# A routed three-layer expert network: gates and sums of squares from feature-major x on TensorE, token rows loaded later, the first expert split early, and tables in bf16 with chunks innermost

## The chip, the core and the metric

One core of a Trainium2 chip runs the whole program. The metric is device time in microseconds (us) of one execution. The engines are PE (TensorE), DVE (VectorE), ACT (ScalarE), POOL (GpSimd) and SP (SyncE); each works through its own list of instructions in order, and they meet by semaphores.

## What is computed

x holds 4096 tokens of 256 features, cond one row of 64 numbers for each batch of 64 tokens. Each token goes to its 2 best of 8 experts, and the weighted sum of the experts' outputs goes through a quantised linear layer and is added to x:

```
var = mean(x * x);  xn = rms_w * (x * rsqrt(var + 1e-6))
gate = softmax(xn @ wg_W + wg_b + (cond @ gg_W + gg_b))        # 8 gates
cw   = the 2 largest gates of a token, the others 0
h1 = relu(x @ W1[e] + b1[e])       # 256 -> 512
h2 = relu(h1 @ W2[e] + b2[e])      # 512 -> 512
y  = sum_e cw[e] * (h2 @ W3[e] + b3[e])       # 512 -> 256
w_scale = mean(|w|); q_w = sign(w) * (|w| > w_scale / 2)
i_scale = max(|y|) / 127; q_y = clip(round(y / i_scale), -128, 127)
out = x + (q_y @ q_w.T) * w_scale * i_scale + bias
```

## The kernel before, in words

The program has four stages.

**Router.** x comes twice from memory: feature-major (xT, eight transfers of 512 tokens into x_feat) and token-major (x_tok), pair by pair on SP's queue, behind six small loads. PE multiplies each of 32 chunks of 128 tokens (stationary) with the scaled gate weights (8 moving columns) in fp32 (L1031). ACT squares the token rows and adds them up with an accumulator (L534), then takes a square root (L547). DVE scales the gates, finds the two largest of each token (L743 to L752), and from the ranks and totals that PE makes (L1041, L1042) works out a slot for each of the 8192 pairs of token and expert (L764 to L787). Every expert's slots are padded to tiles of 256 pairs.

**Tables.** To turn "pair has slot" into "slot has pair", DVE compares slot rows and slot tiles with counted numbers, which gives one-hot matrices (L797, L802), ACT and DVE scale the tile matrices by column and partition number, and PE multiplies them (L1058), in four halves: 0 and 1 for the pairs of the first expert of a token, 2 and 3 for the second. The first two give the rows of tile 0 (take_row, L824 to L826), and POOL gathers them (L449). The others are multiplied within tile 0 and give all of take_row and put_row (L860 to L871). Meanwhile DVE counts which expert each tile has and how many weight pieces must be ready at it (L836 to L852, tile_e and the pace tables). PE transposes gathered rows (L1097) once POOL has set extra, the number of tiles beyond the least, and DVE the pace tables. Between these, PE multiplies the identity with itself (keep_busy, L1017).

**Experts.** Every fp32 value is held as a rounded fp32r part and a rest, and a product is three fp32r matmuls (L1085, L1086, L1089; L1113 to L1115). A pass over a tile on PE: first layer, transposes of the next tile's rows, third layer of the tile before, second layer. ACT adds the bias and rounds (L600, L603), DVE makes the rest (L896). Expert weights are eight pieces (two fillings of four) of 1024 columns that ACT rounds (L543) and DVE splits (L902); those of expert 0 for tile 0 are split on POOL (L442). POOL gathers the rows for the tile after next (L474, L478) and scatters results (L494). POOL's gather for tile 2 and SP's load of expert 1 wait for put_ready, which DVE sets with the last step of put_row; the gather waits for take_ready too.

**Tail.** The two result rows of a token are weighted, added, quantised, multiplied and added to x.

Each engine's order is written out by hand; no scheduler moves anything.

## Time and profile before

| | us |
|---|---|
| median of 3 runs (575.27 to 578.82) | 577.7 |
| the profiled execution | 576.3 |
| its span | 574.4 |
| PE busy | 490.2 (85%) |
| DVE busy | 330.7 (58%) |
| ACT busy | 320.2 (56%) |
| POOL busy | 217.1 (38%) |

The times of the trace are counted from the start of the span. The first 105 us are the router, the tables and tile 0; from there to about 515 us TensorE runs tile after tile, and the rest is the tail. Busy shares are over the whole span and say little of a stage.

### The profile page before, as it was taken

To read this page: it belongs to the slowest core of one execution; us is meant where nothing else is said; L and a number is where in the kernel's file an instruction comes from. 1 tells how busy PE (TensorE), PEld (TensorE's weight loads), DVE (VectorE), ACT (ScalarE), POOL (GpSimd) and SP (SyncE) were. 2 spreads that over 40 slices of the span, in tenths; PEclk is the share of its full clock that TensorE was granted. 3 is DMA by queue.
4 is the path that set the end of the run, shared out by engine and by line. 5 is a ranking of instruction groups with operands and counts; after the bars stand their busy time and mean duration, and the time that the engine had idled before them with its cause. 6 is when DMAs were issued, how large, how long until landed. Compare 5 with 4: busy or idle time off the path is not lost.

```text
span 574.4 us, 13256 instructions
## 1 busy us (share of the span) xinstructions
PE 490.2 (85%) x3929; PEld 480.2 (84%) x3930; DVE 330.7 (58%) x475; ACT 320.2 (56%) x647; POOL 217.1 (38%) x353
## 2 busy tenths in 40 slices
PE   5960747999999999999999999999999999973163
PEld 5950747999999999999999999999999999973052
DVE  1149975647733674385346634763674663438995
ACT  2550835457644873675547555754874754538173
POOL 3024052334544445443454434544445453331300
...
DMA packets 28609, 58.35 MB, mean 102 GB/s; under 512 B 4016, under 2 KB 20784, under 8 KB 27440
## 3 DMA queue, kind: packets, MB, share of 16 engines
...
## 4 chain that ended last, share of the span: by engine, by line
PE 79%; DVE 14%; DMA 2%; issue 2%; SPq 1%; ACT 0%; DVEq 0%; ACTq 0%
PE bank L1085 18%; PE bank L1086 18%; PE bank L1089 18%; PE bank L1113 6%; PE bank L1115 6%; PE bank L1114 6%; PE bank L1031 4%; PE bank L1097 3%; DVE stage L959 2%; DVE amax L964 2%; DVE slot L995 1%; DMA slot<-in_xT 1%; DMA out<-slot 1%; DVE room L802 1%; SPq L339 1%
## 5 line engine op out<-in xcount | busy, mean ns | idle before, releaser
L600 ACT ACTIVATE bank<-bank,b_col 128x256 f32<-128x256 f32 x280 | 113.4, 444 | 150.3 <-PE bank L1089 133.4
L1085 PE MATMUL bank<-h1T_rounded,ring 128*128 128x256 f32 x560 | 140.2, 283 | 3.6 <-DVE h1T_rest L896 3.6
L1086 PE MATMUL bank<-h1T_rounded,ring 128*128 128x256 f32 x560 | 140.0, 283 | 0.0
L1085 PEld LDWEIGHTS bank<-h1T_rounded,ring 128*128 128x128 f32 x560 | 106.3, 190 | 3.9 <-issue 3.9
L1086 PEld LDWEIGHTS bank<-h1T_rounded,ring 128*128 128x128 f32 x560 | 106.3, 190 | 0.0
L896 DVE TENSOR_TENSOR h2T_rest<-bank,h2T_rounded 128x512 fp32r<-128x512 f32 x70 | 47.0, 687 | 100.9 <-ACT h2T_rounded L603 100.9
L494 POOL DMA_INDIRECT pair_rows<-y_both,put_now x70 | 76.8, 1098 | 56.0 <-DVE y_both L927 32.4
L1089 PE MATMUL bank<-h1T_rest,ring 128*128 128x256 f32 x560 | 89.7, 282 | 0.0
L1113 PE MATMUL bank<-ring,h2T_rounded 128*128 128x256 f32 (+1 forms) x280 | 82.5, 295 | 7.5 <-issue 7.5
L478 POOL DMA_INDIRECT rows<-in_x,take_now x72 | 71.3, 990 | 41.6 <-POOL take_now L474 29.4
L902 DVE TENSOR_TENSOR ring<-stage,ring x60 | 69.5, 1220 | 24.4 <-ACT ring L543 22.6
L1115 PE MATMUL bank<-ring,h2T_rest 128*128 128x256 f32 (+1 forms) x280 | 79.5, 284 | 0.0
L1114 PE MATMUL bank<-ring,h2T_rounded 128*128 128x256 f32 (+1 forms) x280 | 79.5, 284 | 0.0
L543 ACT ACTIVATE ring<-stage (+1 forms) x64 | 62.5, 1047 | 28.7 <-issue 25.1
L1089 PEld LDWEIGHTS bank<-h1T_rest,ring 128*128 128x128 f32 x560 | 76.6, 189 | 0.0
L1085 PE MATMUL bank<-xt_rounded,ring 128*128 128x256 f32 x280 | 74.2, 286 | 1.7 <-DVE xt_rest L918 1.7
L896 DVE TENSOR_TENSOR h1T_rest<-bank,h1T_rounded 128x512 fp32r<-128x512 f32 x70 | 48.2, 690 | 46.0 <-ACT h1T_rounded L603 45.9
L1086 PE MATMUL bank<-xt_rounded,ring 128*128 128x256 f32 x280 | 73.9, 286 | 0.0
L474 POOL COPY take_now<-take_row 128x1 int32 (+1 forms) x72 | 11.0, 184 | 153.6 <-PE bank L1097 145.3
L1113 PEld LDWEIGHTS bank<-ring,h2T_rounded 128*128 128x128 f32 x280 | 53.5, 191 | 9.4 <-issue 9.1
L1089 PE MATMUL bank<-xt_rest,ring 128*128 128x256 f32 x280 | 56.8, 285 | 0.0
L1085 PEld LDWEIGHTS bank<-xt_rounded,ring 128*128 128x128 f32 x280 | 53.8, 192 | 2.3 <-issue 2.3
...
## 6 DMA issues: line engine op xcount, KB each, us to landing
...
slot<-in_xT SPq DMA_DIRECT2D x8, 512.0 KB, 10.2
...
rows<-in_x,take_now POOLq DMA_INDIRECT x72
pair_rows<-y_both,put_now POOLq DMA_INDIRECT x70, 2.5
```

Source lines behind the costliest of these rows:

```text
L478: nc.gpsimd.indirect_dma_start(rows[h][:, :], None, x, bass.IndirectOffsetOnAxis(ap=take_now[h][:, 0:1].bitcast(U32), axis=0)).then_inc(ga ...
L494: nc.gpsimd.indirect_dma_start(pair_rows, bass.IndirectOffsetOnAxis(ap=put_now[h][:, 0:1].bitcast(U32), axis=0), y[h][:, :], None).then_in ...
L543: nc.scalar.activation(ring[:, bass.ds(side * SLOT + piece % EC * (2 * CH), CH)], raw_chunk(piece), ACT.Copy).then_inc(chunks_rounded, 1)
L600: last = nc.scalar.activation(part, part, ACT.Relu, bias=bias[:, bass.ds(e * MK + (2 * b + m), 1)])
L896: V.tensor_tensor(dst[1][:, col], psum[b][:, :], dst[0][:, col].bitcast(F32), ALU.subtract).then_inc(ready, 1)
L902: V.tensor_tensor(ring[:, bass.ds(at + CH, CH)], raw_chunk(piece), ring[:, bass.ds(at, CH)].bitcast(F32), ALU.subtract).then_inc(chunks_do ...
L1085: PE.matmul(dst, rounded, part, start=(k == 0), stop=False)
L1086: PE.matmul(dst, rest, part, start=False, stop=False)
L1089: last = PE.matmul(dst, rounded, src[1][:, k * TW:(k + 1) * TW], start=False, stop=(k == chunks - 1))
L1113: PE.matmul(dst, part[0], rounded, start=(k == 0), stop=False)
L1114: PE.matmul(dst, part[0], rest, start=False, stop=False)
L1115: last = PE.matmul(dst, part[1], rounded, start=False, stop=(k == MK - 1))
```

## The change

- **Router.** xT leads SP's queue alone; the small loads go to ACT's queue. PE now has the gate weights stationary (8 columns and a ninth that is zero) and 512 tokens moving, so that gates come out expert-major; ACT squares feature-major x (two halves, which DVE adds), ACT rounds the sums and DVE makes the rest, and PE adds them up over the partitions by a stationary operand that is one in the ninth column alone. ACT copies the nine rows out, and PE transposes them back to token-major. The square root's table is loaded at the start.
- **Token rows** are loaded once all gates are turned.
- **Expert 0's first four pieces** are rounded on ACT from group 6 on and split on DVE ahead of the mean, not on POOL after it. The second four are a fixed loop in tile 0.
- **Slots.** The copy of the totals, one product and two comparisons leave the chain or move behind the tables.
- **Tables.** Numbers and slots are bf16, the chunk index is the innermost one, the numbers are written out in full by POOL (2048 and 1408 a partition), and DVE makes all row and column matrices; ACT keeps the scaling by partition number. DVE waits for the first gather's issue before it goes on with half 2, and does half 3 and the pace tables behind the features of tile 0.
- **In tile 0**, take_row's remainder comes after the first layer's rest, and put_row after the second layer's.

```diff
-half = C * P // 2
+EX = E + 1
+squares = [slots[3][:, n * HK * TG:(n + 1) * HK * TG].rearrange("p (k t) -> p k t", k=HK) for n in range(2)]
+square_sums = [slots[3][:, (2 * HK + n) * TG:(2 * HK + n + 1) * TG] for n in range(2)]
+gateT = [slots[2][0:EX, n * TG:(n + 1) * TG] for n in range(2)]
+HC = C // 2
+HALF = (P + 3 * NU) * HC // 2
 onehot_r, onehot_t, is_in_tile = [], [], []
-for k in range(2):
-    onehot_r.append(slots[2 - k][:, 0:half].bitcast(BF16).rearrange("p (c r) -> p c r", c=C))
-    onehot_t.append(slots[2 - k][:, half:half + C * NU].bitcast(BF16)
-                    .rearrange("p (c v t) -> p c v t", c=C, v=2))
-    is_in_tile.append(slots[2 - k][:, half + C * NU:half + C * NU + C * NU // 2].bitcast(BF16)
-                      .rearrange("p (c t) -> p c t", c=C))
+for n in range(4):
+    words = slots[2 - n // 2][:, n % 2 * HALF:(n % 2 + 1) * HALF].bitcast(BF16)
+    onehot_r.append(words[:, 0:P * HC].rearrange("p (r c) -> p r c", c=HC))
+    onehot_t.append(words[:, P * HC:(P + 2 * NU) * HC].rearrange("p (v t c) -> p v t c", v=2, c=HC))
+    is_in_tile.append(words[:, (P + 2 * NU) * HC:(P + 3 * NU) * HC].rearrange("p (t c) -> p t c", c=HC))
+numbers = slots[2][:, 2 * HALF:2 * HALF + (P + NU) * HC // 2].bitcast(BF16)
+each_r = numbers[:, 0:P * HC].rearrange("p (r c) -> p r c", c=HC)
+each_t = numbers[:, P * HC:(P + NU) * HC].rearrange("p (t c) -> p t c", c=HC)
...
-    for dst, src in ((rms_sb[:, :], rms), (wg_sb[:, :, :], wg.rearrange("(k p) e -> p k e", p=P)),
-                     (condT_sb[:, :], condT), (gg_sb[:, :], gg), (wgb_sb[:, :], wgb.partition_broadcast(NB)),
-                     (ggb_sb[:, :], ggb.partition_broadcast(NB))):
-        sp.dma_start(dst, src).then_inc(small_in, 16)
     for g in range(NX):
         sp.dma_start(x_feat[:, :, g * TG:(g + 1) * TG],
                      xT[:, g * TG:(g + 1) * TG].rearrange("(k p) t -> p k t", p=P)).then_inc(feat_in[g], 16)
-        sp.dma_start(x_tok[:, g * GC * H:(g + 1) * GC * H].rearrange("p (c h) -> p c h", c=GC),
-                     x[g * TG:(g + 1) * TG, :].rearrange("(c p) h -> p c h", p=P)).then_inc(tok_in[g], 16)

     def load_expert(e, slot):
...
+    sp.wait_ge(gateT_turned, NX)
+    for g in range(NX):
+        sp.dma_start(x_tok[:, g * GC * H:(g + 1) * GC * H].rearrange("p (c h) -> p c h", c=GC),
+                     x[g * TG:(g + 1) * TG, :].rearrange("(c p) h -> p c h", p=P)).then_inc(tok_in, 16)
     sp.wait_ge(put_ready, 1)
...
-    step(count(count_r[:, :], [[1, P]]))
     step(count(count_t[:, :], [[1, NU]]))
     step(count(count_e[:, :], [[1, E]], base=-E))


     step(count(col_no[:, :].rearrange("p (k c) -> p k c", k=2), [[-1, 2], [1, C]], base=1))
+    step(count(each_r, [[1, P], [0, HC]]))
+    step(count(each_t, [[1, NU], [0, HC]]))
...
-    pool.wait_ge(chunks_rounded, EC)
-    for piece in range(EC):
-        at = piece * 2 * CH
-        nc.gpsimd.tensor_tensor(ring[:, at + CH:at + 2 * CH], raw_chunk(piece),
-                                ring[:, at:at + CH].bitcast(F32), ALU.subtract).then_inc(chunks_done, 1)
...
+        pool.sem_inc(first_issued, 1)
...
+    pool.wait_ge(tok_in, 16 * NX)
...
+    for dst, src in ((rms_sb[:, :], rms), (wg_sb[:, :, :], wg.rearrange("(k p) e -> p k e", p=P))):
+        act.dma_start(dst, src).then_inc(router_in, 16)
+    for dst, src in ((condT_sb[:, :], condT), (gg_sb[:, :], gg), (wgb_sb[:, :], wgb.partition_broadcast(NB)),
+                     (ggb_sb[:, :], ggb.partition_broadcast(NB))):
+        act.dma_start(dst, src).then_inc(small_in, 16)
...
-    for g in range(NX):
-        act.wait_ge(tok_in[g], 16)
-        for c in range(g * GC, (g + 1) * GC):
-            col = slice(c * H, (c + 1) * H)
-            last = nc.scalar.activation(squares[:, col], x_tok[:, col], ACT.Square, accum_out=sumsq[:, c:c + 1])
-        last.then_inc(squared, 1)
+    act.wait_ge(ident_ready, 1)
+    nc.scalar.activation(root[:, 0:1], ident[:, 0:1], ACT.Sqrt)
+
+    def round_chunk(piece, side):
+
+        nc.scalar.activation(ring[:, bass.ds(side * SLOT + piece % EC * (2 * CH), CH)],
+                             raw_chunk(piece), ACT.Copy).then_inc(chunks_rounded, 1)
+
+    def square_group(g):
+        act.wait_ge(feat_in[g], 16)
+        if g >= 2:
+            act.wait_ge(squares_added, g - 1)
+        nc.scalar.activation(squares[g % 2], x_feat[:, :, g * TG:(g + 1) * TG], ACT.Square
+                             ).then_inc(squares_done, 1)
+
+    def round_sums(g):
+        act.wait_ge(squares_added, g + 1)
+        if g >= 2:
+            act.wait_ge(gateT_done, g - 1)
+        nc.scalar.activation(sums_split[g % 2][0][:, :], square_sums[g % 2], ACT.Copy).then_inc(sums_rounded, 1)
+
+    def copy_gates(g):
+        act.wait_ge(gateT_done, g + 1)
+        if g >= 2:
+            act.wait_ge(gateT_turned, g - 1)
+        nc.scalar.activation(gateT[g % 2], p_gateT[g % 2][0:EX, :], ACT.Copy).then_inc(gateT_copied, 1)
+
+    for g in range(NX + 2):
+        if g < NX:
+            square_group(g)
+        if 1 <= g <= NX:
+            round_sums(g - 1)
+        if g >= 2:
+            copy_gates(g - 2)
+        if g >= NX - 2:
+            act.wait_ge(raw_ready, EC)
+            round_chunk(g - (NX - 2), 0)
...
-    def distances_of(first, count):
-        for c in range(last_part.start + first, last_part.start + first + count):
-            last = nc.scalar.activation(onehot_r[last_k][:, c, :], count_r[:, :], ACT.Square, scale=-1.0,
-                                        bias=slot_r[:, last_k, c:c + 1])
-        last.then_inc(distances, 1)
-
-    def tiles_times_partition(n):
-        k, part = halves[n]
+    for n in range(4):
         act.wait_ge(in_tile_ready, n + 1)
-        nc.scalar.activation(onehot_t[k][:, part, 1, :], is_in_tile[k][:, part, :], ACT.Copy,
-                             scale=part_no[:, k:k + 1]).then_inc(onehots_p, 1)
-
-    def tiles_times_column(n):
-        k, part = halves[n]
-        for c in range(part.start, part.stop):
-            last = nc.scalar.activation(onehot_t[k][:, c, 0, :], is_in_tile[k][:, c, :], ACT.Copy,
-                                        scale=float(c + 1 - k))
-        last.then_inc(columns_a, 1)
-
-    distances_of(0, 6)
-    tiles_times_partition(0)
-    tiles_times_column(0)
-    tiles_times_partition(1)
-    distances_of(6, C // 2 - 6)
-    act.wait_ge(distances, 2)
-    last_rows_at = onehot_r[last_k][:, last_part, :]
-    nc.scalar.activation(last_rows_at, last_rows_at, ACT.Relu, scale=-1.0, bias=one_e[:, 0:1]
-                         ).then_inc(last_rows, 1)
-    tiles_times_partition(2)
-    tiles_times_partition(3)
+        nc.scalar.activation(onehot_t[n][:, 1, :, :], is_in_tile[n], ACT.Copy,
+                             scale=part_no[:, n // 2:n // 2 + 1]).then_inc(onehots_p, 1)
...
+        if isinstance(tile, int) and n == 0:
+            act.wait_ge(tables_done, 2)
+            for piece in range(EC, FILL):
+                round_chunk(piece, 1)
+            return
...
+    def add_squares(g):
+        dve.wait_ge(squares_done, g + 1)
+        if g >= 2:
+            dve.wait_ge(sums_rounded, g - 1)
+            dve.wait_ge(sums_ready, g - 1)
+        V.tensor_tensor(square_sums[g % 2], squares[g % 2][:, 0, :], squares[g % 2][:, 1, :], ALU.add
+                        ).then_inc(squares_added, 1)
+
+    def rest_of_sums(g):
+        dve.wait_ge(sums_rounded, g + 1)
+        if g >= 2:
+            dve.wait_ge(gateT_done, g - 1)
+        rounded, rest = sums_split[g % 2]
+        V.tensor_tensor(rest[:, :], square_sums[g % 2], rounded[:, :].bitcast(F32), ALU.subtract
+                        ).then_inc(sums_ready, 1)
+
+    for g in range(NX + 1):
+        if g < NX:
+            add_squares(g)
+        if g >= 1:
+            rest_of_sums(g - 1)
+        if g == 2:
+            batch_gates()
+        elif g == 4:
+            output_weights()
+    for piece in range(EC):
+        dve.wait_ge(chunks_rounded, piece + 1)
+        split(piece, 0)
...
-    step(V.tensor_copy(tot[:, :].rearrange("p (e c) -> p e c", e=E),
-                       p_total[:, 0:CW].rearrange("p (c e) -> p e c", e=E)))
-    step(V.tensor_tensor_scan(incl[:, :], seg[:, :], tot[:, :], 0.0, ALU.mult, ALU.add))
+    step(V.tensor_tensor_scan(incl[:, :], seg[:, :], p_total[:, 0:CW], 0.0, ALU.mult, ALU.add))
...
+    step(V.tensor_tensor(slot_at[:, :], slot_at[:, :], chosen16[:, :], ALU.mult))
+    step(V.tensor_reduce(slot[:, 1, :], by_ce(slot_at[:, :]), AX.X, ALU.max))
+    step(V.tensor_reduce(slot[:, 0, :], by_ce(slot_at[:, :]), AX.X, ALU.add))
+    step(V.tensor_tensor(slot[:, 0, :], slot[:, 0, :], slot[:, 1, :], ALU.subtract))
...
+    def tiles_of(n):
+        V.tensor_tensor(is_in_tile[n], half(slot_t, n).unsqueeze(1).to_broadcast([P, NU, HC]), each_t,
+                        ALU.is_equal).then_inc(in_tile_ready, 1)
+
+    def columns_of(n):
+        dve.wait_ge(in_tile_ready, n + 1)
+        V.tensor_tensor(onehot_t[n][:, 0, :, :], is_in_tile[n],
+                        half(col_no.rearrange("p (k c) -> p k c", k=2), n).unsqueeze(1).to_broadcast([P, NU, HC]),
+                        ALU.mult).then_inc(columns_ready, 1)
+
+    def rows_of(n):
+        V.tensor_tensor(onehot_r[n], half(slot_r, n).unsqueeze(1).to_broadcast([P, P, HC]), each_r,
+                        ALU.is_equal).then_inc(rows_ready, 1)
+
+    tiles_of(0)
+    tiles_of(1)
+    columns_of(0)
+    rows_of(0)
+    columns_of(1)
+    rows_of(1)
...
+    dve.wait_ge(first_issued, 1)
+    tiles_of(2)
+    columns_of(2)
+    rows_of(2)
+
+    def pace_of_tiles():
+        past_te = past[:, :].rearrange("p (t e) -> p t e", t=NT)
+        ends = tile_end[:, 0:E - 1].unsqueeze(1).to_broadcast([P, NT, E - 1])
+        step(V.tensor_tensor(past_te, count_t[:, 0:NT].unsqueeze(2).to_broadcast([P, NT, E - 1]), ends, ALU.is_ge))
+        step(V.tensor_reduce(tile_x[:, :], past_te, AX.X, ALU.add))
+        V.tensor_copy(tile_e[:, :], tile_x[:, :])
+        step(V.tensor_tensor(pace[:, 1:NT], tile_x[:, 1:NT], tile_x[:, 0:NT - 1], ALU.add))
+        for dst, pieces in ((pace_i, FILL), (pace_w2, FILL - W3_PIECES), (pace_w1, FILL - W2_PIECES - W3_PIECES)):
+            last = V.tensor_scalar(dst[:, 1:NT], pace[:, 1:NT], float(EC), float(pieces), ALU.mult, ALU.add)
+        step(last)
+        dve.sem_inc(paced, 1)
...
+        if isinstance(tile, int) and n == 0:
+            all_rows()
+            for piece in range(EC, FILL):
+                dve.wait_ge(chunks_rounded, piece + 1)
+                split(piece, 1)
         if later(tile, n, 1):
             results(tile, n - 1)
         if not last:
-            split_some(tile, n)
+            if later(tile, n, 1):
+                split_some(tile, n)
             rest_of_hidden(tile, n, p_l2, h2T_rounded, h2T, h2T_ready)
+        if isinstance(tile, int) and n == 0:
+            results_rows()
         if isinstance(tile, int):
             weights_of_pairs(2 * n)
...
-    tiles_times_column(3)
-    all_rows()
-    results_rows()
+    tiles_of(3)
+    columns_of(3)
+    rows_of(3)
+    pace_of_tiles()
     turns(dve, turn)
...
-        for c in range(g * GC, (g + 1) * GC):
-            for k in range(HK):
-                PE.matmul(p_gate[:, c * E:(c + 1) * E], x_feat[:, k, c * P:(c + 1) * P], wgf[:, k, :],
-                          start=(k == 0), stop=(k == HK - 1))
+        if g >= 2:
+            pe.wait_ge(gateT_copied, g - 1)
+        for k in range(HK):
+            PE.matmul(p_gateT[g % 2][0:EX, :], wgf[:, k, 0:EX], x_feat[:, k, g * TG:(g + 1) * TG],
+                      start=(k == 0), stop=False)
+
+    def sums_by_expert(g):
+        pe.wait_ge(sums_ready, g + 1)
+        rounded, rest = sums_split[g % 2]
+        PE.matmul(p_gateT[g % 2][0:EX, :], ninth[:, :], rounded[:, :], start=False, stop=False)
+        PE.matmul(p_gateT[g % 2][0:EX, :], ninth[:, :], rest[:, :], start=False, stop=True).then_inc(gateT_done, 1)
+
+    def gates_by_token(g):
+        pe.wait_ge(gateT_copied, g + 1)
+        for c in range(GC):
+            at = (g * GC + c) * EX
+            last = PE.transpose(p_gate[:, at:at + EX], gateT[g % 2][:, c * P:(c + 1) * P], ident[0:EX, 0:EX])
+        last.then_inc(gateT_turned, 1)
...
+        for c in range(HC):
+            last = PE.matmul(p_table[n // 2][:, 0:2 * NU], onehot_r[n][:, :, c],
+                             onehot_t[n][:, :, :, c].rearrange("p v t -> p (v t)"),
+                             start=(n % 2 == 0 and c == 0), stop=(n % 2 == 1 and c == HC - 1))
...
-    keep_busy(17)
-
-
-    pe.wait_ge(paced, 1)
+    keep_busy(26)
```

How the change moves instructions, at three places.

DVE, from the split of tile 0's first-layer results on, before (h1T_rest and h2T_rest are the rests of the two layers, the ring rows the splits of weight pieces):

```order
L860 COPY stage<-bank 128x176
L861 TENSOR_TENSOR stage<-stage,bank 128x176
L862 SCALAR_TENSOR_TENSOR stage<-stage 128x88
L863 TENSOR_SCALAR take_row<-stage 128x84
L868 SCALAR_TENSOR_TENSOR stage<-stage 128x88
L869 TENSOR_TENSOR stage<-stage 128x88
L870 TENSOR_SCALAR stage<-stage 128x88
L871 SCALAR_TENSOR_TENSOR put_row<-stage 128x88
L896 TENSOR_TENSOR h1T_rest<-bank,h1T_rounded 128x512 x2
```

and now:

```order
L898 TENSOR_SCALAR take_row<-stage 128x84 [waits vec_step]
L697 TENSOR_TENSOR ring<-stage,ring 128x1024 [waits vec_step,chunks_rounded]
L697 TENSOR_TENSOR ring<-stage,ring 128x1024 [waits chunks_rounded] x3
L931 TENSOR_TENSOR h2T_rest<-bank,h2T_rounded 128x512 [waits h2T_rounded] x2
L903 SCALAR_TENSOR_TENSOR stage<-stage 128x88
L904 TENSOR_TENSOR stage<-stage 128x88 [waits vec_step]
L905 TENSOR_SCALAR stage<-stage 128x88 [waits vec_step]
L906 SCALAR_TENSOR_TENSOR put_row<-stage 128x88 [waits vec_step]
```

put_row came right behind take_row and ahead of the first layer's rest; now four weight pieces and both rests of the second layer stand between the two.

PE, one group of the router now (bank<-slot_50,gate_in are the gates, h1T and ninth the sums, ident the transposes; before, a group was 8 matmuls of 8 columns):

```order
L1072 MATMUL bank<-slot_50,gate_in 9x512 [waits gateT_copied,feat_in4]
L1072 MATMUL bank<-slot_50,gate_in 9x512
L1078 MATMUL bank<-h1T_rest,ninth 9x512 [waits sums_ready]
L1079 MATMUL bank<-h1T_rest,ninth 9x512
L1085 MATMUL bank<-ident,room 128x9 [waits gateT_copied]
L1085 MATMUL bank<-ident,room 128x9 x3
```

The gates of a group now wait for ACT's copy of the group two before.

ACT, from the last partition scalings on, now (room and slot_50 are the table matrices, prob the logits):

```order
L585 ACTIVATE room<-room,part_no 128x1408 [waits in_tile_ready] x2
L585 ACTIVATE slot_50<-slot_50,part_no 128x1408 [waits in_tile_ready] x2
L588 ACT_TABLE_LOAD
L588 ACTIVATE prob<-prob 128x256 [waits logits_ready]
L602 ACTIVATE bank<-bank,b_col 128x256 [waits l1_done,bias_in]
```

The order is as before, but the last scaling now waits for a comparison that DVE makes behind the features of tile 0.

## Rows read from the trace of the kernel before

**Rows 1.** The page, part 2: PE's busy tenths in 40 slices of the span.
```profile
PE   5960747999999999999999999999999999973163
```

**Rows 2.** Windows, PE: window, length, busy (count), granted clock, DMA share, GB/s.
```profile
95.00:98.00 3.00, 3.00 (x16) 0.50 0.98 415
70.00:72.00 2.00, 2.00 (x20) 1.00 0.03 8
```

**Rows 3.** Timeline of PE: start, duration, engine, line, operation, count, idle before.
```profile
15.95 20.63 PE L1031 MATMUL bank<-gate_in,slot 128*128 128x8 f32 x96
36.51 1.22 PE L1038 MATMUL bank<-is_first_sb,rows 64*128 64x256 f32 x2
...
59.09 4.21 PE L1017 MATMUL bank<-ident 128*128 128x128 f32 x18 [7.05 <-DVE small L787]
...
69.82 3.99 PE L1017 MATMUL bank<-ident 128*128 128x128 f32 x34
79.91 1.12 PE L1097 MATMUL bank<-ident,rows 128*128 128x128 f32 x4 [6.09 <-DVEq L853]
...
94.62 0.49 PE L1085 MATMUL bank<-h1T_rounded,ring 128*128 128x256 f32 x1 [3.64 <-DVE h1T_rest L896]
...
101.90 0.28 PE L1085 MATMUL bank<-xt_rounded,ring 128*128 128x256 f32 x1
...
104.75 0.60 PE L1097 MATMUL bank<-ident,rows 128*128 128x128 f32 x4
```

**Rows 4.** Timeline of DVE: router's chain, tables, put_row, splits.
```profile
16.70 0.49 DVE L720 TENSOR_SCALAR fw_pos<-fw_sb,thr 128x512 f32<-128x512 f32 x1
17.22 0.75 DVE L721 SCALAR_TENSOR_TENSOR fw_pos<-fw_sb,thr,fw_pos 128x512 f32<-128x512 f32 x1
...
37.83 0.42 DVE L737 TENSOR_TENSOR prob<-bank,small 128x256 f32<-128x256 f32 x1 [2.49 <-PE bank L1038]
...
40.57 1.99 DVE L747 TENSOR_TENSOR is_first_sb<-y_both,small 128x256 f32<-128x256 f32 x1
...
59.42 3.15 DVE L797 TENSOR_TENSOR room<-small,stage 128x1408 bf16<-128x1408 f32 x2
62.49 2.29 DVE L802 TENSOR_TENSOR room<-small,stage 128x2048 bf16<-128x2048 f32 x1
...
92.78 0.25 DVE L871 SCALAR_TENSOR_TENSOR put_row<-stage 128x88 int32<-128x88 f32 x1
...
97.54 4.63 DVE L902 TENSOR_TENSOR ring<-stage,ring  x4 [1.75 <-issue]
```

**Rows 5.** Timeline of ACT.
```profile
35.89 3.90 ACT L543 ACTIVATE ring<-stage 128x1024 fp32r<-128x1024 f32 x4 [1.82 <-SPq L351]
...
77.82 1.28 ACT L588 ACT_TABLE_LOAD   x1
...
85.78 0.81 ACT L600 ACTIVATE bank<-bank,b_col 128x256 f32<-128x256 f32 x2 [6.25 <-PE bank L1089]
86.62 0.60 ACT L603 ACTIVATE h1T_rounded<-bank 128x512 fp32r<-128x512 f32 x1
```

**Rows 6.** Timeline of POOL.
```profile
6.38 0.60 POOL L423 IOTA stage<- 128x88 f32 x1
39.87 9.86 POOL L442 TENSOR_TENSOR ring<-stage,ring 128x1024 fp32r<-128x1024 f32 x4 [32.89 <-ACT ring L543]
71.14 3.13 POOL L449 DMA_INDIRECT rows<-in_x,take_row  x1 [21.42 <-DVEq L827]
...
78.00 0.23 POOL L466 TENSOR_SCALAR extra<-scatters_f 128x1 int32<-128x1 f32 x1
...
95.60 0.95 POOL L478 DMA_INDIRECT rows<-in_x,take_now  x1 [0.30 <-issue]
```

**Rows 7.** Groups by line and form, POOL, 0 to 20 us.
```profile
L423 POOL IOTA stage<- 128x128 bf16 x1 | 0.2, 243 | 0.1
```

**Rows 8.** Transfers of xT (L341): time from issue to landing.
```profile
DMA to landing us min/median/max: 3.6/10.2/11.1
```

230 lines of the change are left out of this document (100 added, 130 removed).

## The prediction, made before the changed kernel was run

> **What bounds the kernel now.** I read the page's slices first, then the windows, then each engine's timeline up to 110 us. The page's PE digits are 9 from slice 8 to slice 35 [rows 1]: from 104.75 us, where the rows of tile 2 are transposed [rows 3], TensorE is the bound and no wait stands out. The change touches nothing there, nor in the tail. What is left is the ramp before it, about 105 us, where the engines wait for each other. In order of time: router passes on PE, of which 96 stand in one row of 20.63 us from 15.95 us, then the batch matmul to 37.73 us; the slot chain on DVE from 37.83 us until its end starts PE's fillers at 59.09 us; tables until the first transposes at 79.91 us; then tile 0, whose second layer starts at 94.62 us and ends at 101.90 us [rows 3, 4]. Every microsecond that the stream from 104.75 us starts earlier is one off the span.
>
> **Clock.** The granted clock is 0.50 (1.2 GHz) at 95 to 98 us and 1.00 (2.4 GHz) at 70 to 72 us [rows 2]. The same 128-column pass takes 4.21 us / 18 = 0.234 us at 59 us, and 3.99 / 34 = 0.117 us at 70 us [rows 3], so the lower level also ruled at 59 us, whatever the column says there.
>
> **1. Router on PE.** Removed: 128 passes of 8 columns at 20.63 / 96 = 0.215 us, 27.5 us. Added per group of 512 tokens: two fp32 matmuls (two passes each), two fp32r matmuls for the sums and four transposes. A 256-column fp32 pass takes 1.22 / 2, about 0.6 us with its tail, spaced 0.43 us at the low level [rows 3]; 512 columns are 0.85 us there and half at the high one. A group's gates thus cost 3.4 us low, 1.7 us high; its sums 0.85 or 0.43 us; its transposes, at 0.21 or 0.12 us each, 0.85 or 0.5 us. No row has a 9-column stationary operand, so low and high levels are my two ends. I take high after the first two groups: the passes at 59 us were followed by fast ones at 66 us, and here the columns stream without a break for 6.8 us.
> Group g+1 needs the copy of group g-1, which follows its sums: period 1.71 + 0.43 + 0.6 (copy, as the PSUM copy in [rows 5]) + 0.2 of handovers = 2.95 us. ACT has 1.0 + 0.6 + 0.6 = 2.2 us per group [rows 5], DVE 2 x 0.6 us; both lie beside PE.
> Start: xT now leads the queue. The quickest of its transfers landed 3.6 us after its issue [rows 8], so about 4.5 us; the others follow by 0.52 MB / 415 GB/s = 1.3 us [rows 2], all by 14 us and expert 0 by 19 us. ACT's eight DMA issues (about 0.5 us each) and a 1.28 us table load put its first square at 6.8 us. Gates 0 and 1 at the low level end near 11.3 us, sums 0 at 11.7 us, gates 2 start at 12.3 us, gates 7 at 12.3 + 5 x 2.95 = 27.1 us; the last transposes end near 32.2 us.
> Added on DVE: the four splits of expert 0, 4.63 / 4 = 1.16 us each [rows 4], after the last rest at 29.3 us and bounded by ACT's fourth rounding at 32.5 us: they end at 34.1 us, 1.9 us later than PE. Mean to multiply: 0.2 + 0.3 + 0.4 + 0.9 us; the 1.28 us table load is gone since the square root is loaded first. The multiply starts at 35.9 us, not 37.83 us: **gain 1.9**. These and the gains below are lead times against the kernel before, each with the one ahead of it inside.
> **A new wait:** POOL must make two tables of 2048 and 1408 numbers before consts_ready, for which DVE waits at group 2. An IOTA of 128 numbers takes 0.243 us [rows 7], one of 88 in pairs 0.60 us [rows 6]. Slopes: 0.9 ns a number, or 6.8 ns. The first gives 3.1 us, the second 23.5 us. The patterns here have 16 in a row, nearer to the 128; with 8 ns per row, as the pairs show, 1.7 us more. I take 5 us: ready at 12 us, as DVE gets there.
>
> **2. Slot chain on DVE.** POOL's four splits ran 9.86 us from 39.87 us [rows 6]. Meanwhile four of DVE's 256-element instructions took 1.99 to 2.45 us (one stands), 8.87 us together, against 0.42 us each before and after [rows 4]: 8.87 - 1.68 = 7.2 us. That goes with the splits. Also gone from the chain: the PSUM copy of totals (0.46), two comparisons moved back (0.92, but the matmul of ranks behind chosen16 is now waited for, +0.4), and of four product and sum instructions one (0.2). Sum 8.2 us: 21.2 becomes 13.0, slots at 48.9 us, against 59.1 us: **gain 10.2 in all**, the 1.9 included.
> The Trainium skill, GPSIMD Engine Reference, section 1, says that POOL shares its SBUF interfaces with DVE instructions of two SBUF inputs. By that rule, the trace agrees at 40 to 50 us; it speaks against what follows, since the table instructions run beside POOL's scalars and the second gather.
>
> **3. Tables.** Before: 1.54 us for 1408 elements, 2.2 us for 2048 [rows 4]. Now all operands are 2-byte and dense. No row shows that form. A float32 TENSOR_SCALAR of 512 takes 0.49 us where a SCALAR_TENSOR_TENSOR of 512, with two inputs, takes 0.75 us [rows 4], so the engine has forms at about twice the rate. Ends: unchanged price or half. I take half (0.8 and 1.13 us), since nothing of 4 bytes or with a repeated last element is left. Six instructions before the second table: 5.5 us; at the old price 10.6 us.
> The Trainium skill, VectorE: DVE Perf Modes, section on the tier table, gives tensor_tensor twice the rate for bf16 in SBUF, and 1224 ns for 2048 elements. By that rule the six would be about 6.0 us.
> PE warms from 48.9 for 4.2 us, runs table 0, eight fillers, table 1: 1.2 + 1.9 + 1.3 us, done at 57.2 us. Four small DVE steps, 0.9 us: first indices at 58.1 us. DVE now stays quiet for both issues: 1.0 us each instead of 3.13 us [rows 6] and 0.3 between, to 60.6 us. Landing takes 2 us, POOL's scalars to extra 2.6 to 3.1 us (before, 75.66 to 78.23 us [rows 6]): PE starts at 63.7 us, not 79.91 us: **gain 16.2**. Fillers (52 passes, 6.0 us) bridge to it, so layer 1 runs at the high level, 2.9 us instead of 5.2 us.
>
> **4. Tile 0.** After the split features (65.8 us) DVE does tables 3 (2.7 us) and the shortened pace (2.0 us) to 70.5 us. Exp comes later than before: its input tile is ready at 66.2, then one ACT scaling (1.5 us), the table load (1.28 us [rows 5]) and Exp itself (0.4 us) to 69.5 us, and only then ACT's first bias, due at 67 us. What cover hid the table load is gone: 2.5 us lost. ACT's halves (0.81 + 0.60 us each [rows 5]) end at 71.0 and 72.4 us, DVE's rest at 73.2 us; layer 2 starts at 73.3 us instead of 94.62 us. It takes 5.75 us at the high level instead of 7.3 us: ends 79.05, not 101.90 us: **gain 22.8**.
>
> **5. What is late next.** put_row is now written after the four splits and both rests of layer 2; POOL's next gather waits for it, and PE transposes those rows before anything else. Splits 75.9 to 80.5 us, rests to 81.9 us, four steps: put_ready 83.0 us. Before, it came at 93.03 us, 11.7 us ahead of need [rows 3, 4]. From it to the end of the second issue took 3.5 us [rows 6]: 86.6 us, and landing about 2 us, with expert 1's 2 MB released by the same semaphore: 88.7 us. PE is free at 81.95 us: **6.8 us lost**. It starts again low, as it did after its wait at 94.62 us, whose passes ran at 0.50 until 98 us [rows 2, 3]: about 3.5 us at half speed, **1.8 us lost**. Net 104.75 - 88.7 - 1.8 = 14.2 us.
>
> **Sum.** On the profiled execution 576.3 (span 574.4) - 14.2 = 562.1; the median of the three runs is 1.4 higher, so **563.5 us**.
>
> **Rivals.**
> *PE stays low through the router.* Period 3.4 + 0.85 + 0.85 = 5.1 us; the last transposes end at 46 us, mean at 46.2 instead of 34.1: 12.1 us lost, 575.6 us. For: 8-column passes stayed at 0.215 us for 28 us. Against: those streamed 8 columns, these 512. Chance 0.18.
> *Tables at the old price.* 5.1 us before the first gather, part of it again at tables 3: 569 us. Chance 0.12.
> *POOL's numbers at 6.8 ns.* consts_ready at 30.3 us; DVE, in order, stops at group 2, and 5.5 periods follow: mean at 50 us, 15.9 us lost, 579.4 us, slower than before. It decides from 6 ns a number on. Against: the 128-number row. Chance 0.05.
> *The gather is not late* (DVE gets its steps in before PE needs rows): 8.6 us better, 555 us. Against: the order written in the program. Chance 0.08.
> My forecast: 0.57.
>
> **Numbers.** Leaving out 555 and 579.4 and the ends of 575.6: range 556 to 574 us. A measurement here tells about 1%, 5.8 us. Faster by more: forecast, gather, old price, and a third of the first rival's spread, 0.80. Same 0.16, slower 0.04.
>
> **What would show it.** Router matmuls at 0.43 us a pass; slot chain without a 2 us instruction; table instructions at 0.8 and 1.1 us; first rows transposed near 64 us; a PE gap of about 7 us near 82 us, put_row ahead of it. Wrong if PE passes stay at 0.85 us, or if no gap comes.

## The result

The change made the kernel slower: 587.08 us (median of 4 runs, 586.56 to 588.24) against 576.49 us for the kernel before in the same comparison, a ratio of 1.018 [1.014, 1.022] (the brackets are a 95% interval, here and below): certainly slower, and by about 2%. The forecast was 563.5 us in a range of 556 to 574. The profiled execution took 587.34 us with a span of 585.3 us, where the sum expected a span of 560.2.

The page of the changed kernel, its parts 1 and 2:

```profile
PE 507.9 (87%) x3899; PEld 470.0 (80%) x3900; DVE 329.1 (56%) x498; ACT 312.1 (53%) x574; POOL 208.3 (36%) x350
...
PE   4852989499999999999999999999999999973272
PEclk9985686789999999999999999999999999996678
```

The digits are 9 from slice 8 on, as in [rows 1]: the stream behind the ramp is as it was. The span grew by 10.9 us and the rows of tile 2 are transposed 10.4 us later (115.16 us against 104.75 us in [rows 3]), so all of the loss lies ahead of that instruction, where the prediction put the place to look. Timeline of PE up to there (start, duration, engine, line, operation, count, idle time before):

```profile
10.24 5.91 PE L1072 MATMUL bank<-slot,gate_in 128*9 128x512 f32 x8 [6.95 <-DVEq L721]
...
17.48 1.88 PE L1072 MATMUL bank<-slot,gate_in 128*9 128x512 f32 x4 [0.56 <-ACT room L564]
...
20.69 1.88 PE L1072 MATMUL bank<-slot,gate_in 128*9 128x512 f32 x4 [0.42 <-ACT room L564]
...
55.16 4.21 PE L1058 MATMUL bank<-ident 128*128 128x128 f32 x18 [5.90 <-DVEq L836]
59.16 5.37 PE L1118 MATMUL bank<-room 128*128 128x176 bf16 x16
64.35 3.59 PE L1058 MATMUL bank<-ident 128*128 128x128 f32 x16
67.74 5.37 PE L1118 MATMUL bank<-room 128*128 128x176 bf16 x16
72.93 7.60 PE L1058 MATMUL bank<-ident 128*128 128x128 f32 x52
80.37 0.60 PE L1163 MATMUL bank<-ident,rows 128*128 128x128 f32 x4
...
85.60 10.58 PE L1118 MATMUL bank<-slot 128*128 128x176 bf16 x32
96.01 1.03 PE L1163 MATMUL bank<-ident,rows 128*128 128x128 f32 x4
...
115.16 1.11 PE L1163 MATMUL bank<-ident,rows 128*128 128x128 f32 x4 [8.10 <-DMA rows<-in_x,take_now]
```

The rows that matter are those of L1118, the table matmuls. They take 5.37 + 5.37 + 10.58 = 21.3 us for 64 instructions, back to back and with no idle time in front, so a busy share does not betray them. Against the forecast, step by step (us; each line is the time from the milestone above it):

| stretch ends with | before, at | forecast, at | after, at | forecast step | after step | lost |
|---|---|---|---|---|---|---|
| first operation behind the router | – | 34.1 | 40.25 | 34.1 | 40.25 | 6.2 |
| slots, PE's fillers start | 59.1 | 48.9 | 55.1 | 14.8 | 14.9 | 0.1 |
| indices of the first gather | 70.8 | 58.1 | 74.0 | 9.2 | 18.9 | 9.7 |
| first rows transposed | 79.9 | 63.7 | 80.4 | 5.6 | 6.4 | 0.8 |
| layer 2 of tile 0 ends | 101.9 | 79.05 | 104.1 | 15.4 | 23.7 | 8.3 |
| rows of tile 2 transposed | 104.75 | 88.7 | 115.2 | 9.6 | 11.1 | 1.5 |

The sum of the last column is 26.5 us (from unrounded values). Behind the last line the forecast had put another 1.8 us for the low clock, and only 0.5 us came, net, against the kernel before (10.9 of span less 10.4 of start): 26.5 + 0.5 - 1.8 is the missing 25.1 us of span. Two lines hold two thirds of it, and both contain table matmuls; the third is the start. The rest of the chain came as forecast, and these are the parts to look at on DVE (timeline of DVE, changed kernel):

```profile
6.64 3.49 DVE L720 TENSOR_SCALAR gate_in<-gate_in,y_both 128x8 f32<-128x8 f32 x2 [4.26 <-DMA gate_in<-in_wg]
...
57.62 1.22 DVE L850 TENSOR_TENSOR room<-small,room 128x2048 bf16<-128x2048 bf16 x1
58.75 0.88 DVE L845 TENSOR_TENSOR room<-room,y_both 128x1408 bf16<-128x1408 bf16 x1
...
73.22 0.36 DVE L868 COPY stage<-bank 128x4 f32<-128x4 f32 x2 [11.32 <-PE bank L1118]
...
107.14 0.25 DVE L906 SCALAR_TENSOR_TENSOR put_row<-stage 128x88 int32<-128x88 f32 x1
```

DVE builds a table at the new price (1.22 us against 2.29 us in [rows 4]) and is then idle for 11.32 us until PE has added the tables up: the gain of the bf16 tables lies in front of a wait that has grown by more. The first row is the start: two instructions of 8 elements in 3.49 us, and PE's first matmul waits for them.

The kernel before was measured anew beside each group of experiments: its medians were 576.57 us beside experiment 1, 575.74 us beside 2, 4 and the first kernel of 5, and 575.44 us beside the rest. Times from different groups are thus comparable to about 1 us.

### The profile page after: what moved, and what is told of

Read it like the earlier page. It is cut to its first block, busy times and chain, and to the rows that moved or that the text cites. A ratio compares the mean times of both kernels' runs of the same rounds, so it can differ in the third digit from the quotient of the medians.

```text
span 585.3 us, 13075 instructions
## 1 busy us (share of the span) xinstructions
PE 507.9 (87%) x3899; PEld 470.0 (80%) x3900; DVE 329.1 (56%) x498; ACT 312.1 (53%) x574; POOL 208.3 (36%) x350
## 4 chain that ended last, share of the span: by engine, by line
PE 82%; DVE 7%; DMA 5%; issue 2%; ACT 2%; POOLq 1%; POOL 0%; DVEq 0%; ACTq 0%; SPq 0%
PE bank L1151 17%; PE bank L1152 17%; PE bank L1155 17%; PE bank L1178 6%; PE bank L1180 6%; PE bank L1179 6%; PE bank L1118 4%; PE bank L1163 3%; PE bank L1072 3%; PE bank L1058 3%; DMA out<-slot 1%; DVE slot L1033 1%; DMA rows<-in_x,take_now 1%; DMA stage<-pair_rows 1%; DMA gate_in<-in_wg 1%
## 5 line engine op out<-in xcount | busy, mean ns | idle before, releaser
L498 POOL DMA_INDIRECT pair_rows<-y_both,put_now x70 | 75.6, 1081 | 56.8 <-DVE y_both L956 30.9
L1178 PE MATMUL bank<-ring,h2T_rounded 128*128 128x256 f32 (+1 forms) x280 | 83.6, 299 | 6.4 <-issue 6.4
L697 DVE TENSOR_TENSOR ring<-stage,ring (+1 forms) x64 | 74.2, 1220 | 21.9 <-ACT ring L544 21.7
L1180 PE MATMUL bank<-ring,h2T_rest 128*128 128x256 f32 (+1 forms) x280 | 80.4, 287 | 0.0
L1179 PE MATMUL bank<-ring,h2T_rounded 128*128 128x256 f32 (+1 forms) x280 | 80.4, 287 | 0.0
L1151 PE MATMUL bank<-xt_rounded,ring 128*128 128x256 f32 x280 | 72.8, 282 | 1.8 <-DVE xt_rest L947 1.7
L1152 PE MATMUL bank<-xt_rounded,ring 128*128 128x256 f32 x280 | 72.7, 282 | 0.0
L478 POOL COPY take_now<-take_row 128x1 int32 (+1 forms) x72 | 10.9, 182 | 164.9 <-PE bank L1163 142.4
L1178 PEld LDWEIGHTS bank<-ring,h2T_rounded 128*128 128x128 f32 x280 | 54.6, 195 | 8.3 <-issue 8.0
L1179 PEld LDWEIGHTS bank<-ring,h2T_rounded 128*128 128x128 f32 x280 | 54.7, 195 | 0.0
```

The costliest lines, as they stand in the source:

```text
L498: nc.gpsimd.indirect_dma_start(pair_rows, bass.IndirectOffsetOnAxis(ap=put_now[h][:, 0:1].bitcast(U32), axis=0), y[h][:, :], None).then_in ...
L697: V.tensor_tensor(ring[:, bass.ds(at + CH, CH)], raw_chunk(piece), ring[:, bass.ds(at, CH)].bitcast(F32), ALU.subtract).then_inc(chunks_do ...
L1151: PE.matmul(dst, rounded, part, start=(k == 0), stop=False)
L1152: PE.matmul(dst, rest, part, start=False, stop=False)
L1178: PE.matmul(dst, part[0], rounded, start=(k == 0), stop=False)
L1179: PE.matmul(dst, part[0], rest, start=False, stop=False)
```

## The experiments

**1. How far apart PE reads its columns.** The theory after reading the trace: the moving operand of a table matmul now steps 32 bytes from column to column (16 bf16 chunks stand innermost) where it stepped 2 before. The rival: something else made these matmuls slow, such as the clock. With only the layout changed, K chunks stand innermost and the other 16/K blocks outermost, so that PE's step is 2K bytes. The edit (the same for the tile part, with its own K):

```diff
-onehot_r.append(words[:, 0:P * HC].rearrange("p (r c) -> p r c", c=HC))
+onehot_r.append(words[:, 0:P * HC].rearrange("p (o r i) -> p o r i", r=P, i=KR))
...
-last = PE.matmul(p_table[n // 2][:, 0:2 * NU], onehot_r[n][:, :, c],
-                 onehot_t[n][:, :, :, c].rearrange("p v t -> p (v t)"),
+last = PE.matmul(p_table[n // 2][:, 0:2 * NU].rearrange("p (v t) -> p v t", v=2),
+                 onehot_r[n][:, c // KR, :, c % KR], onehot_t[n][:, :, c // KT, :, c % KT],
```

K = 1, 2, 4 and 8 in both operands. Expected of K = 1:

> The changed kernel with the table matrices laid out with chunks outermost again, for PE's operands and DVE's alike; all else stays, the bf16 numbers too. Stride theory (PE reads both table operands at a step of 32 bytes, 64 table matmuls at 0.33 us instead of 0.08): table matmuls 0.08 us apart, about 16 us less on PE; DVE's table instructions back at 1.6 and 2.3 us, since slots are then repeated along the innermost index, 5 to 6 us of it ahead of the first gather; span near 573. Clock theory (the table matmuls are slow because TensorE is at its low level there): 0.15 us apart at best, and with DVE slower the span stays at 580 or above.

Expected of K = 2:

> The changed kernel with only two chunks innermost and the other eight steps outermost: PE's step is 4 bytes, DVE's operands stay dense 2-byte pairs. Stride theory: table matmuls 0.08 to 0.09 us apart, table instructions on DVE still near 0.9 and 1.2 us, ramp 17 to 18 us shorter, span near 567. Clock theory: matmuls no faster than 0.15 us, span 577 or more.

Expected of K = 4:

> Four chunks innermost, PE's step is 8 bytes. The Trainium skill, SBUF - State Buffer, on 16-byte lines: full rate takes at least two reads of a line, so 8 bytes are still free. By that rule as two chunks: 0.08 us, span near 567. If the cost grows with the step from 2 bytes on, 0.12 us or more.

Expected of K = 8:

> Eight chunks innermost, PE's step is 16 bytes, one read to a line. By the page's rule of two reads of a line the matmuls are slow, as at 32 bytes: 0.33 us, span near 585. By its other sentence, that 8 bf16 are free, 0.08 us, span near 567.

Measured (spacing is the row of 16 less the duration of the last one, by 15):

| step | time, us | ratio to before | 16 matmuls | spacing | DVE, 1408 / 2048 elements |
|---|---|---|---|---|---|
| 2 B (K = 1) | 581.60, 4 runs | 1.009 [1.006, 1.012] | 1.37 (second table) | 0.075 | 2.8 / 3.8 |
| 4 B (K = 2) | 569.80, 4 runs | 0.988 [0.983, 0.992] | 1.43 | 0.079 | 1.44 / 2.02 |
| 8 B (K = 4) | 569.49, 1 run | – | 2.72 | 0.159 | 0.89 / 1.22 |
| 16 B (K = 8) | 581.93, 1 run | – | 5.27 | 0.318 | 0.89 / 1.22 |
| 32 B (the change) | 587.08, 4 runs | 1.018 [1.014, 1.022] | 5.37 | 0.324 | 0.89 / 1.22 |

The table matmuls and the start of tile 2 with K = 4, and then the same with K = 8 (timelines of PE):

```profile
54.85 2.75 PE L1125 MATMUL bank<-room 128*128 128x176 bf16 x16
59.22 2.72 PE L1125 MATMUL bank<-room 128*128 128x176 bf16 x16
...
74.02 5.29 PE L1125 MATMUL bank<-slot 128*128 128x176 bf16 x32
...
97.18 1.12 PE L1170 MATMUL bank<-ident,rows 128*128 128x128 f32 x4 [8.89 <-DMA rows<-in_x,take_now]
```

```profile
53.92 5.25 PE L1125 MATMUL bank<-room 128*128 128x176 bf16 x16
62.38 5.27 PE L1125 MATMUL bank<-room 128*128 128x176 bf16 x16
...
80.10 10.37 PE L1125 MATMUL bank<-slot 128*128 128x176 bf16 x32
...
109.54 1.11 PE L1170 MATMUL bank<-ident,rows 128*128 128x128 f32 x4 [8.10 <-DMA rows<-in_x,take_now]
```

The two kernels differ in nothing else, DVE's instructions have the same durations, and tile 2 comes 12.4 us earlier; the times differ by 12.4 us too (one run each). The step is the cause. From 4 to 8 and from 8 to 16 bytes the spacing doubles; from 16 to 32 it stays. Between K = 8 and K = 2 the time falls by 12.1 us, too, although K = 2 pays more on DVE. K = 1 shows the other side: PE is as fast as it was, but DVE's comparisons are dearer than in the kernel before (2.8 and 3.8 against 1.6 and 2.29 us), so that the span was 579.8 us where 573 was expected. Two things are in that price. The multiplication by column number, which does not read the table of numbers, took 1.61 us with K = 1 and 0.89 us with K = 4; the comparison of the same 1408 elements, which reads single numbers 16 elements apart, took 2.8 us. K = 2 was expected at 0.9 and 1.2 us on DVE and took 1.44 and 2.02; experiment 6 shows why.

The Trainium skill, Advanced Engine Details and Errata, section Memory Cachelines, says that SBUF is read in lines of 16 bytes, that accesses to one line keep full speed and that two hits on a line are wanted to hide its latency. By that rule a step of 8 bytes, two hits on a line, would still be free; the trace agrees that the price stops growing at 16 bytes, but 8 bytes already double the spacing, and only 4 were nearly free. The other reading in the expectation of K = 8, that 16 bytes are free, is refuted by its 0.318 us.

**2. Which of the two operands.** The same layout code, with K = 16 in one operand and K = 1 in the other.

```diff
-KR, KT = 1, 1
+KR, KT = 16, 1   # stationary operand (rows) at 32 bytes, moving one (tiles) at 2
...
+KR, KT = 1, 16   # the other way round, a kernel of its own
```

Expected with the stationary operand at 32 bytes:

> The changed kernel with the row matrices (PE's stationary operand) left at 16 chunks innermost, a step of 32 bytes, and the tile matrices (the moving operand) with chunks outermost, a step of 2 bytes. If the moving operand alone sets the cost: table matmuls 0.08 us apart, weight loads up to 0.15 us beside them. If the weight load is what is slow: 0.15 to 0.33 us apart.

Expected with the moving operand at 32 bytes:

> The converse: row matrices with chunks outermost, tile matrices at 16 innermost. If the moving operand alone sets the cost: 0.33 us apart, as in the changed kernel, with weight loads of 0.10 us. If the weight load is slow: 0.08 us.

Measured: 580.46 and 592.29 us (one run each, spans 578.4 and 590.2). Groups of the table matmuls (nanoseconds min/median/max, first and last start, form), the stationary operand at 32 bytes first:

```profile
L1125 PEld LDWEIGHTS bank<-slot x32: 140/144/160, 85.1 to 87.4; 128*128 128x128 bf16 x32
L1125 PE MATMUL bank<-slot x32: 238/239/296, 85.1 to 87.5; 128*128 128x176 bf16 x32
```

and the moving one at 32 bytes:

```profile
L1125 PEld LDWEIGHTS bank<-slot x32: 95/118/128, 91.7 to 101.2; 128*128 128x128 bf16 x32
L1125 PE MATMUL bank<-slot x32: 477/497/498, 91.7 to 101.5; 128*128 128x176 bf16 x32
```

A weight load (PE reading its stationary operand, PEld in the rows) from 32-byte steps takes 144 ns instead of the 98 ns of K = 1, but stays beside the matmul in front of it: 32 table matmuls are through in 2.4 us. The moving operand alone gives the full price, 9.8 us for the 32. On DVE the two kernels pay about the same per table (2.7 + 1.6 + 1.2 us against 0.9 + 0.9 + 3.8), so the 11.8 us between them are PE's moving operand.

**3. The clock.** The traces at hand answer this. Windows of PE in the changed kernel (window, length, busy and count, granted clock, DMA share, GB/s):

```profile
61.00:63.00 2.00, 2.00 (x7) 0.93 0.00 0
...
68.00:70.00 2.00, 2.00 (x7) 0.50 0.00 0
```

The first window lies in table 0, the second in table 1: 7 matmuls in 2 us (those that cross an edge are counted) at a granted clock of 0.93 and as many at 0.50. An instruction bound by the clock takes about twice as long at 0.50. The 128-column passes do (0.117 and 0.22 us), and so do the table matmuls themselves when PE steps 2 bytes (K = 1, timeline of PE, the first row at a granted clock of 0.50, the second at 1.00):

```profile
60.73 2.51 PE L1125 MATMUL bank<-room 128*128 128x176 bf16 x16 [6.91 <-DVE room L857]
...
66.07 1.37 PE L1125 MATMUL bank<-room 128*128 128x176 bf16 x16 [0.75 <-issue]
```

At 32 bytes the clock is not what bounds them. It is the other way round: in every profile in which the moving operand stepped 16 or 32 bytes the granted clock stood at 0.50 at the end of the first table and through the fillers behind it, with 4 or 8 bytes at 1.00. These 16 fillers took 3.4 to 3.6 us in the former (3.59 in the changed kernel, 0.22 us each as at the lower level in [rows 3]) and 1.97 or 1.98 us in the latter. That is a second price of the same step: 1.6 us on these fillers and 1.6 us on tile 0's second layer, which ran 7.4 us behind the last table matmuls and 5.8 us with K = 4. The 52 fillers took 1.6 us longer as well, but of that only about 0.5 us delayed anything: POOL had set extra at 79.77 us and the first rows were transposed at 80.37 us, with K = 4 at 68.60 and 68.70 us.

**4. put_row directly behind take_row.** The forecast named this write as what is late next, and put 6.8 us of wait and 1.8 us of low clock on it.

```diff
                 all_rows()
+                results_rows()
...
-                if isinstance(tile, int) and n == 0:
-                    results_rows()
```

The splits and the rests of layer 2 lie where the dots are. Expected:

> The changed kernel with the four steps of put_row directly behind take_row, ahead of the four splits of tile 0. Late gather theory (PE's 8.1 us wait before tile 2 hangs on put_ready at 107.4 us): put_ready near 100.9 us, rows of tile 2 landed near 107 to 108 us, PE's wait 1 us or less, low clock after it gone; the splits are 1 us later, and they have slack. 6 to 10 us less: 577 to 581. Rival, the wait is one for bandwidth or for the take_row step: the wait stays above 5 us, time within 3 us of 587.

Measured: 580.80 us over 10 runs, ratio 1.009 [1.006, 1.011]. The runs have two values: two at 574.7 and 575.9 us, eight between 579.6 and 582.0. The profiled execution is the one at 574.73 us, and its start is the early one (experiment 5), as in K = 8 above, whose table matmuls take nearly the same time. Between these two executions lie 7.2 us, of which 5.6 us are there when the rows of tile 2 are transposed; between the eight and the changed kernel, about 6. Timeline of PE, put_row early:

```profile
103.90 0.86 PE L1162 MATMUL bank<-ident,rows 128*128 128x128 f32 x4 [2.81 <-DMA rows<-in_x,take_now]
```

The wait fell from 8.10 to 2.81 us. It did not vanish as expected, nor did the low clock behind it (0.60 at 104 to 106 us, 0.55 at 106 to 108). Most of what is left of the wait lies on POOL (timeline of POOL, same kernel; the second row is the same instruction at another tile):

```profile
95.17 2.37 POOL L478 COPY take_now<-take_row 128x1 int32<-128x1 int32 x2 [15.95 <-DVEq L907]
...
104.82 0.31 POOL L478 COPY take_now<-take_row 128x1 int32<-128x1 int32 x2 [3.33 <-PE bank L1162]
```

Two copies of one element took 2.37 us instead of 0.31, while DVE ran its four splits (from 95.13 us, 4.63 us long); that is 2.1 us of the 2.81.

The rival, a wait for bandwidth, has a share too. put_ready also releases SP's load of expert 1. In the changed kernel the second issue ended at 110.90 us, the rows were transposed at 115.16 us, 4.3 us later, and between them the DMA queues moved 426 GB/s (112 to 114 us). With put_row early the same distance was 3.2 us. The forecast took 2 us for the landing. No run separates the two transfers, so how much of it the weight load causes stays open.

**5. The start.** In the changed kernel wg landed at about 6.6 us. POOL's two IOTA instructions and DVE's two scalings of wg, apart (timelines of POOL and DVE, short windows):

```profile
5.84 2.47 POOL L432 IOTA room<- 128x2048 bf16 x1
8.38 1.73 POOL L432 IOTA room<- 128x1408 bf16 x1
```

```profile
6.64 1.69 DVE L720 TENSOR_SCALAR gate_in<-gate_in,y_both 128x8 f32<-128x8 f32 x1 [4.26 <-DMA gate_in<-in_wg]
8.37 1.76 DVE L720 TENSOR_SCALAR gate_in<-gate_in,y_both 128x8 f32<-128x8 f32 x1
```

Together the scalings took 3.49 us. In the kernel before the same two took 0.50 us. Theory: the long IOTA holds DVE up, and a landing only 1 us earlier would avoid it. Rival: 10.24 us is where PE starts for another reason, such as xT landing late. Two kernels: one issues the weights first on SP's queue and makes POOL wait for the scalings, the other only has the wait.

```diff
+sp.dma_start(rms and wg).then_inc(router_in, 16)      # ahead of xT; no more on ACT's queue
...
+pool.wait_ge(wgf_ready, 1)                            # the second kernel has this line alone
 step(count(each_r, [[1, P], [0, HC]]))
```

Weights first and the wait:

> The changed kernel with rms and router weights first on SP's queue, ahead of xT, and POOL's two long tables of numbers only after the router weights are scaled. Late start theory (PE begins at 10.24 us because the weights land at 6.6 us and their scaling then takes 3.5 us beside POOL's IOTA): the two scalings end near 4.8 us, PE begins there, and all that follows is 5 us earlier: 582 us. Rival, the router is bound by its group period and by xT's landing: PE begins earlier but the mean stays within 2 us of 40.25 us, time at 586 to 587. consts_ready moves to about 10.5 us, which is not late.

The wait alone:

> The changed kernel with one wait added: POOL makes its two long tables of numbers only after the router weights are scaled. The weights still come on ACT's queue beside xT. If the late start is the scaling's wait for POOL's IOTA: the two scalings take 0.5 us whenever the weights land (4.8 to 6.6 us), PE begins at 5.5 to 7.3 us, never at 10.2, and the time is 582 to 584. If it is the landing alone: as the changed kernel, 587.

Measured: 582.60 us (ratio 1.012 [1.009, 1.015]) and 584.25 us (1.016 [1.013, 1.019]). DVE's scalings and PE's first group with the weights first:

```profile
3.39 0.56 DVE L721 TENSOR_SCALAR gate_in<-gate_in,y_both 128x8 f32<-128x8 f32 x2 [1.01 <-DMA gate_in<-in_wg]
```

```profile
5.68 5.92 PE L1073 MATMUL bank<-slot,gate_in 128*9 128x512 f32 x8 [2.39 <-DMA slot<-in_xT]
```

PE now waits for xT, the first operation behind the router came at 35.89 us instead of 40.25, and the median is 4.5 us lower (3.7 us when each is taken against the kernel before in its own group). The second kernel is inconclusive: in its profile the weights had landed at about 4.7 us, so that the scalings were over before POOL got to the IOTA, and the added wait held nothing; all four runs lie at 583.7 to 584.9 us, and their starts are not known but for the one profiled. What all profiles together show is this: in three (the changed kernel and the two of experiment 2) the scalings ran beside the IOTA and took 3.49, 3.78 and 3.89 us, in every other one they ran ahead of it and took 0.50 to 0.71 us. In the three, the first scaling started at 6.26, 6.35 or 6.64 us and ended 0.02 to 0.04 us behind the first IOTA each time, and the second likewise behind the second IOTA: DVE's instruction finished when POOL's did, however late it had begun. The IOTAs took 4.27 us with or without it. The cause is argued from these rows; no run moved the IOTA alone with the weights landing late. The early start puts PE at about 5.5 us, the late one at 10.24. K = 8 (581.93 us, early) and the changed kernel (587.08 us, late) differ by as much. The two values of experiment 4 lie 5 to 6 us apart as well, so the eight slower ones are probably late starts, but none of them was profiled. What decides whether wg, on ACT's queue beside 4 MB on SP's, lands at 4.7 or 6.6 us was not found.

**6. All of it together.** Weights first on SP's queue, put_row early, a table of numbers with only as many equal columns as DVE reads, and K = 4 in both, 4 and 2, or 2 in both.

```diff
-step(count(each_r, [[1, P], [0, HC]]))
+step(count(each_r, [[1, P], [0, KN]]))    # KN = 4, 4 and 2
```

K = 4 in both:

> The changed kernel with three repairs together: four chunks innermost (table matmuls 0.17 us apart), put_row directly behind take_row, and rms and router weights first on SP's queue; POOL's tables of numbers shrink to the four columns that are read, 512 and 352 numbers. If the causes found so far add up: 582.6 (early start) - 12.8 (layout) - 7.4 (put_row) = 562.4, and no second value 6 us higher among the runs. If they cover each other (the gather of tile 2 waits for something else once the ramp is short): 566 to 570.

K = 4 for the stationary, 2 for the moving operand:

> As the one before, but the tile matrices, PE's moving operand, with two chunks innermost and the row matrices, its stationary operand, with four. Table matmuls 0.085 us apart instead of 0.17 (2.6 us less over the first two halves, 2.6 over the last two), DVE's four tile comparisons 1.4 us instead of 0.85 (1.0 us more ahead of the first table). If PE bounds the tables: 1 to 3 us less than four and four, 560 to 561. If DVE does: the same or 1 us more.

K = 2 in both:

> As the one before with the row matrices at two chunks innermost too: PE as there, DVE's row comparisons 2.0 us instead of 1.22. 1 to 2 us more than with four and two: 562 to 563.

Measured: 565.45 us (0.982 [0.979, 0.985]), 560.73 us (0.974 [0.971, 0.976]) and 560.34 us (0.974 [0.972, 0.977]). The last two beat both kernels, the one before by 2.6%. K = 4 in both ended between its two expectations (562.4, or 566 to 570): the causes add up but for 3 us, and tile 2 still waited 4.16 us. The step from there to 4 and 2 was 4.7 us, expected 1 to 3, and K = 2 in both was expected 1 to 2 us slower than 4 and 2 and was not; both because DVE did not pay what was expected. With K = 2 in both, the table matmuls and tile 2 on PE are:

```profile
54.85 1.52 PE L1125 MATMUL bank<-room 128*128 128x176 bf16 x16
58.02 1.43 PE L1125 MATMUL bank<-room 128*128 128x176 bf16 x16
66.21 0.66 PE L1170 MATMUL bank<-ident,rows 128*128 128x128 f32 x4 [0.92 <-POOLq L475]
...
88.85 0.99 PE L1170 MATMUL bank<-ident,rows 128*128 128x128 f32 x4 [4.08 <-DMA rows<-in_x,take_now]
```

DVE's instructions in this kernel:

```profile
52.50 0.89 DVE L853 TENSOR_TENSOR room<-room,y_both 128x1408 bf16<-128x1408 bf16 x1
53.30 1.22 DVE L858 TENSOR_TENSOR room<-small,room 128x2048 bf16<-128x2048 bf16 x1
```

The same K = 2 that cost 2.02 us in experiment 1 costs 1.22 us here. The difference is the table of numbers: there the pairs read from it stood 16 elements apart, here they touch. Two other kernels bear this out. In K = 2 of experiment 1 the multiplication, which does not read that table, ran at the full rate beside the slow comparison; and in the kernel with 4 and 2 the tile comparison read pairs that stood 4 elements apart, and two of them took 1.69 us, as fast as with K = 16 (timelines of DVE, K = 2 of experiment 1 first):

```profile
53.81 0.90 DVE L852 TENSOR_TENSOR room<-room,y_both 128x1408 bf16<-128x1408 bf16 x1
54.61 2.01 DVE L857 TENSOR_TENSOR room<-small,room 128x2048 bf16<-128x2048 bf16 x1
```

```profile
51.23 1.69 DVE L848 TENSOR_TENSOR room<-small,room 128x1408 bf16<-128x1408 bf16 x2 [0.15 <-DVE small L837]
```

So DVE's full rate does not need 16 chunks innermost. Pairs are enough, and they need not even touch: 4 elements apart was free, 16 was not, and between the two nothing was measured. Groups of four stood 16 apart in K = 4 of experiment 1 and ran at the full rate. PE's step may then be 4 bytes.

## Why the prediction was wrong

**The bound and the place: right.** PE's stream behind tile 2 did not change, and the span moved by what tile 2 moved (10.9 and 10.4 us).

**Step 1, router on PE: the rate right, the start wrong.** A group's gates took 1.88 us (forecast 1.7 at the high level) and the period was 3.2 us (2.95). The rival of a router at the low clock did not happen. POOL's numbers took 4.27 us where 5 were taken; the 6.8 ns rival is out. But the step had wg landed and scaled by the time xT came, without a term for either: wg landed near 6.6 us and its scaling took 3.5 us beside the IOTA that the same change made long. The forecast looked for a wait of DVE on this IOTA at group 2, and the price was in DVE's instructions beside it: in the profiles with an early start the first operation behind the router came 4.0 to 5.4 us sooner, of the 6.2 us lost in this line.

**Step 2, slot chain: right.** 13.04 us from the multiply to the slots, forecast 13.0 (its own terms take 8.4 us off 21.2, not the 8.2 that it says, which changes nothing); no 2 us instruction is left in it.

**Step 3, tables: the failing step.** The DVE half was right (0.89 and 1.22 us; forecast 0.8 and 1.13). The PE half reads "1.2 + 1.9 + 1.3 us" and "tables 3" gave PE nothing: the matmuls kept the duration of a kernel whose moving operand stepped 2 bytes. They took 21.3 instead of 5.4 us. This fills the lines of 9.7 and 8.3 us in the table: 8.2 us of matmuls and 1.6 us of fillers at the low clock in the first; in the second the last 32 matmuls, for which there was no term, and 1.6 us for a second layer that ran at the low clock and not at the high one, as step 4 had it. Going from 16 bytes to 4 or 8 gave 12 us of the span back. The change of layout was read only from the side of the engine that writes the tables. No row of the trace before could price a wider step, so it was an unknown that wanted a bound on the slow side, and the range had none. The rule on 16-byte lines (the Trainium skill, Advanced Engine Details and Errata, section Memory Cachelines) would have raised the question.

**Also step 3:** the two issues of the first gather took 1.73 and 1.53 us, forecast 1.0 each. DVE was not quiet as assumed: it ran the next table's instructions from 74.13 us on. The wait that was to hold it back until both issues were through had ended before the first of them began, at 74.34 us. POOL's scalars behind them took 1.8 us instead of 2.6 to 3.1, so that only 0.8 us was lost in this line.

**Step 4, Exp: right in order, free in price.** The table load came at 84.85 us and Exp ended at 86.56 us, but PE was busy with table matmuls until 96.01 us, so it cost nothing. With K = 2 in both of experiment 6, PE went from the table matmuls (until 75.58 us) through the transposes into layer 2 without a wait, so it cost nothing there either.

**Step 5, what is late next: right in kind, one term short.** The wait for the rows of tile 2 was 8.10 us (6.8), and PE resumed at 0.50. From put_row to the end of the second issue it took 3.5 us as forecast; the landing took 4.3 us, beside the load of expert 1, where the sum had 2 us without a row for it. Between two executions with an early start, moving put_row gave 7.2 us back.

**The rival on the slow side** was POOL's numbers, with a chance of 0.05; the kernel ended on that side by another mechanism.
